# First logits of a graph attention layer: the source terms of three of five groups fetched by GpSimd gathers, two of five looked up by TensorE

## The chip, the core and the metric

The kernel runs on one core of a Trainium2 chip. The metric is the device time of one execution in microseconds. The engines are TensorE (PE), VectorE (DVE), ScalarE (ACT), GpSimd (POOL) and SyncE (SP), which only issues transfers here. The engines run side by side and meet at semaphores.

## The reference

A graph of 3125 nodes and 50000 edges (plus one self loop a node) passes two attention layers, each followed by a residual sum and a layer norm. Only the first layer's logits matter here:

```python
xp = (x @ W).reshape(N, H, C)                       # 3125 x 1024 by 1024 x 1024, H = 4 heads of C = 256
a_src = jnp.einsum('nhc,hc->nh', xp, att_src)       # four numbers a node
a_dst = jnp.einsum('nhc,hc->nh', xp, att_dst)
e = jax.nn.leaky_relu(a_src[src] + a_dst[dst], 0.2) # four logits an edge
```

After them come a softmax over the edges of each destination, the weighted sum of `xp[src]`, and a second layer of the same kind. All in float32.

## The kernel before

The edges are ordered by destination and cut into 391 chunks of 128. A step is one chunk seen by one window of 64 destinations; a chunk that straddles windows has several steps. There are T = 440 steps, NG = 110 groups of U = 4 steps, and NGC = 98 groups of four chunks (source groups). GU = 5 groups make a unit, NU = 22 units.

The stages follow one another: a setup (it orders edges, turns `x`, builds the two small node tables `nt0` for destinations and `as0` for sources as three bfloat16 parts each), the stage of the **first logits**, a scan for the softmax, the weighted sums of the first layer, and the second layer. Each stage is a block, and a block begins when every engine is through with the one before.

The first-logits stage does two things at once. TensorE computes `xp = x @ W`, one node tile a unit (16 products of 128x512, cut into five slices by `SLICES`; each product shows as two instructions), and between the slices it looks up the terms of one group. A look-up of destinations (`look_up`, L949) multiplies a one-hot matrix by `nt0`. A look-up of sources (`look_up_sources`, L959) multiplies the one-hot of the low seven bits of the source by all of `as0`, four chunks by three parts, 12 instructions a group, and VectorE then picks the right column.

VectorE works in turns, one group each (`turn`): it builds the destination one-hots (`onehots`, L1059), compares the sources' low bits (`compare_sources`, L1077) and high bits (L1080), sums the three parts of the looked-up destinations (`reduce`, L1067), multiplies and reduces the looked-up sources into the table `ga` (`pick_sources`, L1089 and L1093), and forms the slopes of a group four turns back (`slopes`, L1071). Once a unit it moves the finished product out of the accumulator (`evict_xp`, L1102). GpSimd adds the source terms to the destination terms (`sums`, L863 and L865) for all groups. ScalarE issues the loads of the one-hots' operands (`lt_bc`, L897, and `low_bc`, L891), SyncE the stores of `xp`.

The order on each engine is written out by hand, in loops over pairs of units; nothing plans it at run time. Two one-hot buffers and two accumulator banks allow TensorE and VectorE to be some two turns apart. GpSimd issues gathers in other stages: four rows of the edge table in the setup, `xp` rows in the weighted sums, and source rows of the second layer, where four gathers make a group and a one-element clear (L1664) marks the group as fetched. All gathers are issued by one helper, L161.

Of the kernel before, what the change touches and what calls it, by code (L numbers as in the profile page):

```python
# [24 lines left out]
F32 = mybir.dt.float32  # L25
# [6 lines left out]
P = 128  # L32
# [27 lines left out]
LAG = 3  # L60
PICK_UNITS = NGC // GU
NO_DST = 8191
# [246 lines left out]
def gnn_kernel(nc, x, src, dst, w0, att_s, att_d, bias, rms_w, w_down, wl, wr, att1, w_up, out):  # L309
# [5 lines left out]
    low_t = nc.dram_tensor("src_low", (T, P), BF16, kind="Internal").ap()  # L315
    xp_t = nc.dram_tensor("xp_table", ((NT - 1) * P + WN, D), F32, kind="Internal").ap()
# [11 lines left out]
    def setup_sem(name):  # L328
        setup_sems.append(nc.alloc_semaphore(name=name))
        return setup_sems[-1]  # L330

    with top:
# [28 lines left out]
        chi = front.enter_context(nc.sbuf_tensor("chi", [P, NGC, U], F32))  # L361
# [3 lines left out]
        s_xp = sem("p1_xp")  # L365
        FIRST_K = 4

        with ExitStack() as ph:  # L370
# [82 lines left out]
            s_all = setup_sem("s_all")  # L453
            s_low = setup_sem("s_low")
# [73 lines left out]
            with nc.Block() as block:  # L528
                @block.gpsimd
                def _(pool):  # L530
# [146 lines left out]
                def _(dve):  # L677
# [62 lines left out]
                    nc.vector.tensor_copy(chi[:].rearrange("p q j -> p (q j)"), psum[:, 5, 0:NGC * U])  # L740
# [62 lines left out]
        with ExitStack() as ph:  # L803
# [8 lines left out]
            low_bc = sb("low_bc", [P, GU, U, P], BF16)  # L812
# [10 lines left out]
            s_bias = sem("p1_bias")  # L823
            s_xe = sem("p1_xe")
            s_xs = [sem(f"p1_xs{i}") for i in range(2)]
            s_lt = [sem(f"p1_lt{i}") for i in range(GU)]
            s_ot = sem("p1_ot")
            s_pg = sem("p1_pg")
            s_at = sem("p1_at")
            s_es = sem("p1_es")  # L830
            s_lg = sem("p1_lg")
            s_hl = sem("p1_onehot_low")
            s_hh = sem("p1_onehot_hi")
            s_hp = sem("p1_looked_up")
            s_hm = sem("p1_chosen")
            s_hd = sem("p1_picked")
# [16 lines left out]
            with nc.Block() as block:  # L853
                @block.gpsimd
                def _(pool):
                    chunks = StepTiles(pool, ctab, "p1_c", U, NGC * U)

                    def sums(g, i, s):
                        cs = chunks.load(g)
                        pool.wait_ge(s_at, g + 1)  # L860
                        pool.wait_ge(s_hd, min(g + 1, NGC) if isinstance(g, int) else g + 1)
                        wait(pool, s_lg, g - 1)
                        nc.gpsimd.tensor_copy(w9[:, bass.ds(g * U, U), H:2 * H], at_dst[:, i, :, H:2 * H])  # L863
                        for j in range(U):
                            last = nc.gpsimd.tensor_tensor(esum[:, s, j], at_dst[:, i, j, 0:H],  # L865
                                                           ga[:, bass.ds(cs[j], 1), :].rearrange("p a n -> p (a n)"), ALU.add)
                        last.then_inc(s_es, 1)

                    def unit(u, r, static):
                        for i in range(GU):  # L870
                            sums(GU * u + i, i, (GU * r + i) % 2)
                    pairs(pool, unit)
# [15 lines left out]
                def _(act):  # L888
                    def load_low(q, i):
                        wait(act, s_hl, q - (GU - 1))  # L890
                        act.dma_start(low_bc[:, i].rearrange("p j e -> p (j e)"),  # L891
                                      low_t[bass.ds(q * U, U), :].rearrange("j e -> (j e)").partition_broadcast(P))\
                           .then_inc(s_lt[i], 16)
# [47 lines left out]
                def _(pe):  # L941
# [12 lines left out]
                    def look_up_sources(q, s):  # L954
                        pe.wait_ge(s_hl, q + 1)
                        wait(pe, s_hm, q - 1)
                        for j in range(U):
                            for k in range(PARTS):
                                last = nc.tensor.matmul(psum[:, 6 + s, j * NT * H:(j + 1) * NT * H], onehot_low[:, s, j, :],  # L959
                                                        as0[:, :, k, :], start=(k == 0), stop=(k == PARTS - 1))  # L960
                        last.then_inc(s_hp, 1)

                    def halves(u, r, n0, n1):
                        if n0 == 0:
                            wait(pe, s_xe, u - 1)
                        for n in range(n0, n1):
                            k, i = divmod(n, 2)
                            if isinstance(u, int) and u == NT - 1:
                                last = nc.tensor.matmul(
                                    psum[WN * i:WN * (i + 1), 2 * r], xT_all[:, u, k, 0:WN],  # L970
                                    w_sb[:, k, i * 512:(i + 1) * 512], start=(k == 0), stop=(k == KD - 1))
                                continue
                            last = nc.tensor.matmul(  # L973
                                psum[:, 2 * r + i], xT_all[:, u, k, :],
                                w_sb[:, k, i * 512:(i + 1) * 512], start=(k == 0), stop=(k == KD - 1))
                        if n1 == 2 * KD:
                            last.then_inc(s_xp, 1)

                    def products(u, r, k0, k1):
                        halves(u, r, 2 * k0, 2 * k1)  # L980
# [68 lines left out]
                def _(dve):  # L1049
                    nc.vector.tensor_copy(w9[:, :, 2 * H], isfirst[:])  # L1050

                    def loaded(i, m):
                        both = m + 1 if not isinstance(m, int) else min(m + 1, -(-(NGC - i) // GU))
                        return 16 * (m + 1) + 16 * both

                    def onehots(g, i, s, m):
                        dve.wait_ge(s_lt[i], loaded(i, m))
# [5 lines left out]
                    def reduce(g, i, s):  # L1063
                        dve.wait_ge(s_pg, g + 1)
                        wait(dve, s_es, g - (GU - 1))
# [3 lines left out]
                    def slopes(g, s):  # L1069
# [4 lines left out]
                    def compare_sources(q, i, s, m):  # L1074
                        dve.wait_ge(s_lt[i], loaded(i, m))
                        wait(dve, s_hp, q - 1)
                        nc.vector.tensor_scalar(onehot_low[:, s].rearrange("p j e -> p (j e)"),  # L1077
                                                low_bc[:, i].rearrange("p j e -> p (j e)"), pidx[:], None,
                                                ALU.is_equal).then_inc(s_hl, 1)
                        nc.vector.tensor_tensor(  # L1080
                            onehot_hi[:, s], bc(iotar[:, 0:NT].unsqueeze(1), [P, U, NT]),
# [1216 lines left out]
```

## Time and profile before

| | |
|---|---|
| median of 3 runs | 2556.16 us (2547.01 to 2560.29) |
| the profiled execution | 2543.71 us, span 2542.0 us |
| mean granted TensorE clock | 0.909 of full speed |
| busy share of the span | PE 73%, DVE 59%, POOL 47%, ACT 39% |
| first-logits stage | 100.9 to 475.6 us from the span's start |
| gathers in the span | 836, 392 of them in the second layer's logits |

The profiled execution is 12.5 us below the median of the runs. The times in the profile are microseconds from the span's start. "Idle before" is the time that an engine stood still just ahead of a group of instructions, and the name behind the arrow is what ended it; "issue" is time for which the profile shows no wait.

### The profile page before, as it was taken

How to read it: one execution, taken by the hardware profiler on the slowest of the kernel's cores; microseconds unless marked ns; L12 is line 12 of the kernel's file. 1: busy time of each engine (PE TensorE's matmuls, PEld its weight loads, DVE VectorE, ACT ScalarE, POOL GpSimd, SP SyncE). 2: the span in 40 equal slices, each digit the busy share in tenths (PEclk: the TensorE clock that was granted, in tenths of full speed). 3: DMA queues.
4: the chain of work that ended last, by engine and by line, in shares of the span. 5: the costliest groups of instructions: out<-in, count | busy, mean ns of one | idle time of the engine just before them, and what ended most of it. 6: DMA issues, size and time to landing. Idle time of an engine off the chain costs nothing. (4 is left out here: it accounts for less than half of the span.)

```text
span 2542.0 us, 51575 instructions
## 1 busy us (share of the span) xinstructions
PE 1860.6 (73%) x12059; PEld 1282.2 (50%) x12060; DVE 1510.0 (59%) x3657; ACT 999.7 (39%) x3133; POOL 1195.9 (47%) x1696
## 2 busy tenths in 40 slices
PE   4899999867777777677588834666666666756688
PEld 3555555335555554455377723555555455645543
DVE  6677777555555555555599813434434434688868
ACT  3100000246665666565567502222222222356666
POOL 1122222146666666565311173465665655168790
PEclk9999999979999999999889967888888888979999
DMA  8344433068888888888799544566666665598847
GB/s 315 98 104 110 108 103 97 33 212 290 290 284 289 292 284 291 282 283 289 228 324 306 194 127 124 165 191 175 177 174 175 184 178 164 174 289 302 307 179 264
DMA packets 254648, 537.32 MB, mean 211 GB/s; under 512 B 40301, under 2 KB 146422, under 8 KB 254510
## 3 DMA queue, kind: packets, MB, share of 16 engines
q0 software_dynamic: 87696, 275.50, 34.1%
q1 hardware_dynamic: 72670, 174.80, 21.0%
q10 hardware_dynamic: 94176, 85.76, 11.3%
q8 instruction: 47, 0.77, 0.1%
q14 instruction: 59, 0.48, 0.1%
HBM read 447.61 MB, written 101.28 MB: 216 GB/s over the span
## 5 line engine op out<-in xcount | busy, mean ns | idle before, releaser
L1248 ACT ACTIVATE wone<-onehot,w 128x64 f32<-128x64 f32 x1760 | 434.4, 334 | 290.9 <-DVE onehot L1294 175.8
L161 POOL DMA_INDIRECT acc<-xl_table,csrc x392 | 394.9, 1007 | 287.9 <-DMA edge_rows<-acc 146.6
L1737 PE MATMUL banks<-acc,onehot_t 128*128 x880 | 265.7, 453 | 272.5 <-ACT onehot_t L1712 144.1
L1265 PE MATMUL banks<-w_sb,wone 128*64 128x256 f32 x2368 | 344.9, 417 | 138.4 <-DVE acc L1290 55.5
L1765 DVE SCALAR_TENSOR_TENSOR prod<-banks,att_relu 128x1024 f32<-128x1024 f32 x110 | 134.7, 1224 | 419.7 <-issue 234.1
L161 POOL DMA_INDIRECT w_sb<-xp_table,isrc x296 | 297.1, 1004 | 178.3 <-PE banks L1268 97.2
L1737 PEld LDWEIGHTS banks<-acc,onehot_t 128*128 128x128 f32 x880 | 185.9, 220 | 339.1 <-issue 306.1
L973 PE MATMUL banks<-w_sb,acc 128*128 128x512 f32 x736 | 342.1, 604 | 0.0
L1290 DVE TENSOR_TENSOR acc<-banks,acc 128x512 f32 x440 | 304.4, 692 | 0.0
L1265 PEld LDWEIGHTS banks<-w_sb,wone 128*64 128x64 f32 x2368 | 180.0, 145 | 193.6 <-issue 79.9
L1289 DVE TENSOR_TENSOR zacc<-banks,zacc 64x9 f32 x440 | 69.4, 158 | 333.2 <-PE banks L1268 189.1
L1742 PE MATMUL banks<-acc,ident 128*128 x880 | 226.4, 403 | 3.4 <-POOL tabs L1664 2.7
L1265 PE MATMUL banks<-rows_c,wone 128*64 128x256 f32 x1152 | 165.6, 415 | 68.3 <-DVE acc L1290 26.6
L1742 PEld LDWEIGHTS banks<-acc,ident 128*128 128x128 f32 x880 | 180.9, 206 | 38.3 <-issue 4.6
L1708 ACT ACTIVATE away<-lt,edge 128x512 f32<-128x512 bf16 x110 | 79.4, 721 | 304.7 <-DMA edge_rows<-acc 183.2
L973 PEld LDWEIGHTS banks<-w_sb,acc 128*128 128x128 f32 x736 | 131.2, 191 | 122.1 <-issue 122.0
L161 POOL DMA_INDIRECT rows_c<-xp_table,isrc x144 | 143.9, 999 | 92.8 <-PE banks L1268 57.0
L1878 POOL TENSOR_TENSOR scan_buf<-rows,w 128x1536 f32<-128x1536 f32 x55 | 151.7, 2777 | 50.6 <-PE banks L1918 33.0
L863 POOL COPY w<-at_dst 128x16 f32 (+1 forms) x110 | 29.9, 272 | 308.5 <-DVE w L1071 268.7
L1918 PE MATMUL banks<-scan_buf 128*64 128x132 f32 x1760 | 126.9, 287 | 62.6 <-DVE acc L1947 33.7
L1268 PEld LDWEIGHTS banks<-w,onehot 128*64 128x64 f32 x880 | 127.0, 145 | 80.9 <-issue 26.2
L1918 PEld LDWEIGHTS banks<-scan_buf 128*64 128x64 f32 x1760 | 100.0, 138 | 89.6 <-issue 39.7
(340 smaller groups left out, 2848.5 us busy)
## 6 DMA issues: line engine op xcount, KB each, us to landing
edge_rows<-acc ACTq DMA_DIRECT2D x440, 128.0 KB
rows<-edge_rows SPq DMA_DIRECT2D x55, 1024.0 KB, 4.9
lt_bc<-local_dst ACTq DMA_DIRECT2D x110, 128.0 KB, 3.5
lt<-local_dst SPq DMA_DIRECT2D x110, 128.0 KB
w<-acc SPq DMA_DIRECT2D x100, 128.0 KB, 4.3
x_table<-y POOLq DMA_DIRECT2D x25, 512.0 KB, 7.0
acc<-x_table SPq DMA_DIRECT2D x25, 512.0 KB, 4.2
low_bc<-src_low ACTq DMA_DIRECT2D x98, 128.0 KB, 4.1
```

The lines of the kernel that those rows point to most:

```text
L161: return self.pool.indirect_dma_start(out, None, table, bass.IndirectOffsetOnAxis(ap=idx, axis=0), bounds_check=self.bound, oob_is_err=False)
L973: last = nc.tensor.matmul(psum[:, 2 * r + i], xT_all[:, u, k, :], w_sb[:, k, i * 512:(i + 1) * 512], start=(k == 0), stop=(k == KD - 1))
L1248: last = nc.scalar.activation(wone[:, s, j, h, :], onehot[:, s, j, :], ACT.Copy, scale=w9[:, bass.ds(g * U + j, 1), h:h + 1].rearrange("p ...
L1265: nc.tensor.matmul(psum[WN * a:WN * (a + 1), j, k * C:(k + 1) * C], wone[:, s, j, h, :], slots[r][:, j, h * C:(h + 1) * C], start=True, st ...
L1268: nc.tensor.matmul(psum[0:WN, 4 + j, 0:W9], onehot[:, s, j, :], w9[:, bass.ds(i, 1), :].rearrange("p a n -> p (a n)"), start=True, stop=Tr ...
L1290: nc.vector.tensor_tensor(av, psum[:, j, :], av, ALU.add).then_inc(s_acc, 1)
L1708: nc.scalar.activation(away[:], lt[:, s].rearrange("p j e -> p (j e)"), ACT.Abs, bias=edge[:, 0:1]).then_inc(s_ab, 1)
L1737: nc.tensor.matmul(psum[:, 4 * s2 + j, 0:XRW], onehot_t[:, s2, j, :], xr[:, bass.ds(ds[j], 1), :].rearrange("p a n -> p (a n)"), start=Tru ...
L1742: last = nc.tensor.matmul(psum[:, 4 * s2 + j, 0:XLW], ident[:], rows[:, bass.ds(ss[j], 1), :].rearrange("p a n -> p (a n)"), start=False, ...
L1765: nc.vector.scalar_tensor_tensor(out=prod[:, s], in0=psum[:, 4 * s:4 * s + 4, 0:HID], scalar=0.0, in1=bc(att_relu[:].unsqueeze(1), [P, U, ...
L1878: nc.gpsimd.tensor_tensor(msg[:, s, :, 0:POOL_HEADS, 0:HD], rows[:, r, :, 0:POOL_HEADS * HD].rearrange("p j (h c) -> p j h c", c=HD), bc(w ...
L1918: last = nc.tensor.matmul(psum[WN * a:WN * (a + 1), bank, c:c + 2 * HS], onehot[:, u, first + j, :], msg[:, s, j, 2 * a:2 * a + 2, :].rear ...
```

## The change

The source term (four float32) of each node is stored to a table in memory during the setup, in two parts, by SyncE. Of every five source groups of the first 95, the third and the fifth are still looked up by TensorE and picked by VectorE (38 groups); the other 57 and the last three (60 in all) are fetched by GpSimd with one gather a chunk, 128 rows of 16 bytes, straight into `ga`. Behind every gather GpSimd clears a spare buffer of 128x256 elements. Two groups later, when a group's four gathers have landed, a one-element clear marks it: the mark raises the count of fetched groups, by two where the next group is one that TensorE looks up. GpSimd fetches the first group at the end of the setup. VectorE takes over GpSimd's adds and copy (`logits`) and waits, before them, for the count that the group's last chunk needs. TensorE's product slices are cut at whole pairs of products. ScalarE loads the sources' low bits for the two groups only. The semaphores of the stage are cleared behind it, since there are more of them now.

```diff
 LAG = 3
+PICKS = (2, 4)
 PICK_UNITS = NGC // GU
+PICKED = [q for q in range(PICK_UNITS * GU) if q % GU in PICKS]
+APART = 256
+FETCHED = [q for q in range(NGC) if q not in PICKED]
+NPICK = len(PICKED)
...
+    as_t = nc.dram_tensor("a_src_table", (NP, H), F32, kind="Internal").ap()
...
+        apart = front.enter_context(nc.sbuf_tensor("apart", [P, APART], F32))
+        EARLY = 1
...
+        def fetch_sources(pool, turns):
+            gather = PoolGather(pool, N, bound)
+            for p in turns:
+                if p >= 2:
+                    gather.wait(s_ga[p % 2], 64 * (p // 2))
+                    q = FETCHED[p - 2]
+                    gather.wait(s_fetched, q)
+                    gather.wait(s_apart, min(p, len(FETCHED)) * U)
+                    nc.gpsimd.memset(tick[:, q:q + 1], 0).then_inc(s_fetched, 2 if q + 1 in PICKED else 1)
+                if p < len(FETCHED):
+                    for c in range(FETCHED[p] * U, (FETCHED[p] + 1) * U):
+                        gather.rows_of(ga[:, c, :], as_t, csrc[:, c:c + 1]).then_inc(s_ga[p % 2], 16)
+                        spaced = p * U + c % U
+                        gather.wait(s_apart, spaced)
+                        gather.wait(s_fetched, FETCHED[p - 1] if c % U == 0 and p >= 2 else 0)
+                        nc.gpsimd.memset(apart[:], 0.0).then_inc(s_apart, 1)
+            return gather
...
@@ setup block, GpSimd @@
+                    pool.wait_ge(s_csrc, 1)
+                    pool.wait_ge(s_as, 32)
+                    fetch_sources(pool, range(EARLY))
...
@@ setup block, SyncE @@
+                    as_rows = as_t.rearrange("(t p) h -> p t h", p=P)
+                    with nc.allow_non_contiguous_dma(reason="four words a node"):
+                        for i, tiles in enumerate((slice(0, HALF), slice(HALF, NT))):
+                            sp.wait_ge(s_all, i + 1)
+                            sp.dma_start(as_rows[:, tiles, :], a_all[:, tiles, 0:H]).then_inc(s_as, 16)
                     sp.wait_ge(s_et, 16)
+                    sp.wait_ge(s_as, 32)
...
@@ first-logits block, GpSimd: sums and its loop go @@
+                    fetch_sources(pool, range(EARLY, len(FETCHED) + 2))
...
@@ ScalarE @@
                     def unit(u, r, static):
                         for i in range(GU):
+                            if i % 2 == 0 and i // 2 < 2 and static < PICK_UNITS:
+                                load_low(u, i // 2)
                             load_lt(GU * u + i, i)
-                            if GU * static + i < NGC:
-                                load_low(GU * u + i, i)
...
@@ TensorE @@
-                    SLICES = ((0, 3), (3, 6), (6, 9), (9, 12), (12, 16))
+                    SLICES = ((0, 2), (2, 4), (4, 6), (6, 7), (7, 8))
 
                     def unit(u, r, static):
-                        for i, (n0, n1) in enumerate(SLICES):
+                        for i, (k0, k1) in enumerate(SLICES):
                             look_up(GU * u + i, i, (GU * r + i) % 2)
-                            if GU * static + i < NGC:
-                                look_up_sources(GU * u + i, (GU * r + i) % 2)
-                            halves(u + 1, 1 - r, n0, n1)
+                            if i in (1, 3) and static < PICK_UNITS:
+                                look_up_sources(u, i // 2)
+                            products(u + 1, 1 - r, k0, k1)
...
@@ VectorE; slopes goes, reduce no longer waits for s_es @@
+                    def logits(g, i, s, picks):
+                        cs = chunks.load(g)
+                        dve.reg_alu(last_group, chunks.regs[U - 1], 2, ALU.logical_shift_right)
+                        dve.reg_alu(group_of, last_group, 0, ALU.max)
+                        dve.wait_ge(s_at, g + 1)
+                        wait(dve, s_hd, picks)
+                        dve.wait_ge(s_fetched, dve.snap(group_of, min_val=0, max_val=NGC - 1) + 1)
+                        for j in range(U):
+                            last = nc.vector.tensor_tensor(esum[:, s, j], at_dst[:, i, j, 0:H],
+                                                           ga[:, bass.ds(cs[j], 1), :].rearrange("p a n -> p (a n)"), ALU.add)
+                        last.then_inc(s_es, 1)
+                        nc.vector.tensor_copy(w9[:, bass.ds(g * U, U), H:2 * H], at_dst[:, i, :, H:2 * H])
                         dve.wait_ge(s_es, g + 1)
                         nc.vector.scalar_tensor_tensor(out=w9[:, bass.ds(g * U, U), 0:H], in0=esum[:, s], scalar=SLOPE,
                                                        in1=esum[:, s], op0=ALU.mult, op1=ALU.max).then_inc(s_lg, 1)
...
                         for i in range(GU):
-                            turn(u, r, i, static)
+                            turn(u, r, i, isinstance(u, int), isinstance(u, int) and u == 0)
+                            if i in (0, 2) and static < PICK_UNITS:
+                                compare_sources(u, i // 2)
+                            if i == 0 and static <= PICK_UNITS and not (isinstance(u, int) and u == 0):
+                                pick_sources(u - 1, 1)
                             if i == 1:
                                 evict_xp(u, r, LOOP[0] if m is None else m)
+                            if i == 3 and static < PICK_UNITS:
+                                pick_sources(u, 0)
...
@@ between this stage and the next @@
+            nc.clear_and_free_semaphores(first_sems)
```

`load_low`, `look_up_sources`, `compare_sources` and `pick_sources` keep their work and take a unit `u` and `n` (0 or 1, for the groups at places 2 and 4) in place of a group number; the sources' look-ups use one accumulator bank in place of two, and a look-up waits until the one before has been multiplied.

## Rows read from the trace of the kernel before

**Rows 1.** Busy time by stretch (windows), first-logits stage; the first line names the columns
```profile
core 0: us, PE busy (x) PEld busy (x) DVE busy (x) ACT busy (x) POOL busy (x), PEclk, DMA share, GB/s
...
100.90:475.60 374.70, 374.70 (x2322) 196.31 (x2321) 270.13 (x736) 13.92 (x15) 99.35 (x550) 1.00 0.39 101
```

**Rows 2.** Timeline, TensorE's look-ups and products: start us, us, engine line op, count
```profile
259.99 0.25 PE L949 MATMUL banks<-nt,onehot_t 128*128 x4
...
260.64 2.80 PE L973 MATMUL banks<-w_sb,acc 128*128 128x512 f32 x6
...
263.28 0.25 PE L949 MATMUL banks<-nt,onehot_t 128*128 x4
...
448.85 0.25 PE L949 MATMUL banks<-nt,onehot_t 128*128 x4
...
448.95 2.82 PE L973 MATMUL banks<-w_sb,acc 128*128 128x512 f32 x6
...
451.61 0.25 PE L949 MATMUL banks<-nt,onehot_t 128*128 x4
```

**Rows 3.** Waits of VectorE in this stage: us in total, times, longest
```profile
DVE at_dst L1067 <- PE banks L949: 61.1, 73, 3.0
...
DVE picked L1089 <- PE banks L959: 30.0, 78, 0.4
```

**Rows 4.** Groups by line in this stage, then two lines' instructions (duration ns min/median/max)
```profile
L959 PE MATMUL banks<-as,onehot_low 128*128 128x100 bf16 x1176 | 69.6, 207 | 0.0
...
L1093 DVE TENSOR_REDUCE ga<-picked 128x400 f32 (+1 forms) x98 | 85.1, 868 | 12.0 <-DVE picked L1089 2.6
...
L1089 DVE TENSOR_TENSOR picked<-banks,onehot_hi 128x400 f32<-128x400 f32 x98 | 56.1, 573 | 30.0 <-PE banks L959 30.0
...
L1071 DVE SCALAR_TENSOR_TENSOR w<-esum x110: 155/165/175, 113.1 to 476.8; 128x16 f32 x80, 128x16 f32<-128x16 f32 x30
...
L142 DVEq TENSOR_LOAD <-tabs x138: 339/344/1123, 527.3 to 2428.9; - x138
```

**Rows 5.** GpSimd: groups by line over the span, then the second layer's gathers in time
```profile
L161 POOL DMA_INDIRECT acc<-xl_table,csrc x392 | 394.9, 1007 | 287.9 <-DMA edge_rows<-acc 146.6 <-issue 122.2 <-remote 12.7
...
L476 POOL MEMSET acc<- 128x1024 f32 x1 | 0.9, 941 | 0.0
...
L477 POOL MEMSET ident<- 128x128 f32 x1 | 0.2, 194 | 0.0
...
1627.37 1.01 POOL L161 DMA_INDIRECT acc<-xl_table,csrc  x1 [0.30 <-issue]
...
1628.38 0.09 POOL L1664 MEMSET tabs<- 1x1 int32 x1
...
1628.68 1.01 POOL L161 DMA_INDIRECT acc<-xl_table,csrc  x1 [0.21 <-issue]
```

**Rows 6.** GpSimd's copy and VectorE's compares: durations, then one meeting in time
```profile
L863 POOL COPY w<-at_dst x110: 191/200/491, 103.5 to 473.6; 128x16 f32 x80, 128x16 f32<-128x16 f32 x30
...
L1077 DVE TENSOR_SCALAR onehot_low<-low_bc,pidx x98: 342/346/373, 97.1 to 433.6; 128x512 bf16<-128x512 bf16 x98
...
144.90 0.35 DVE L1077 TENSOR_SCALAR onehot_low<-low_bc,pidx 128x512 bf16<-128x512 bf16 x1
...
144.99 0.48 POOL L863 COPY w<-at_dst 128x16 f32 x1 [2.09 <-DVE w L1071]
...
145.16 0.25 DVE L1080 TENSOR_TENSOR onehot_hi<-iotar,chi 128x100 f32<-128x100 f32 x1
```

**Rows 7.** The end of the setup in time, and a load of the stage (page, DMA issues)
```profile
77.44 0.35 ACT L596 ACTIVATE w<-banks 128x32 f32<-128x32 f32 x3 [0.70 <-PE banks L648]
...
91.34 0.60 DVE L791 CAST tabs<-banks 1x440 int32<-1x440 f32 x1
...
92.25 8.80 PE L984 MATMUL banks<-w_sb,acc 128*128 128x512 f32 x16 [2.18 <-PEq L528]
...
lt_bc<-local_dst ACTq DMA_DIRECT2D x110, 128.0 KB, 3.5
```

More of the change, by code:

```diff
@@ L330, in setup_sem, with first_sem @@
         return setup_sems[-1]
+    first_sems = []
+    def first_sem(name):
+        first_sems.append(nc.alloc_semaphore(name=name))
+        return first_sems[-1]
     with top:
@@ L365, in gnn_kernel @@
         s_xp = sem("p1_xp")
-        FIRST_K = 4
+        s_ga = [sem(f"p1_ga{i}") for i in range(2)]
+        s_fetched = sem("p1_fetched")
+        s_apart = sem("p1_apart")
+        apart = front.enter_context(nc.sbuf_tensor("apart", [P, APART], F32))
+        EARLY = 1
+        FIRST_K = 4
+        def fetch_sources(pool, turns):
[15 more added lines that the diff above has]
+            return gather
         with ExitStack() as ph:
@@ L821, in gnn_kernel @@
             assert NB == 4 and KEPT + 8 < NU and GU * NU == NG
-            s_bias = sem("p1_bias")
+            s_bias = first_sem("p1_bias")
             s_xe = sem("p1_xe")
             s_xs = [sem(f"p1_xs{i}") for i in range(2)]
[L826 to L836, printed above, removed]
+            s_lt = [first_sem(f"p1_lt{i}") for i in range(GU)]
+            s_low = [first_sem(f"p1_low{i}") for i in range(2)]
+            s_ot = first_sem("p1_ot")
+            s_pg = first_sem("p1_pg")
+            s_at = first_sem("p1_at")
+            s_es = first_sem("p1_es")
+            s_lg = first_sem("p1_lg")
+            s_hl = first_sem("p1_onehot_low")
+            s_hp = first_sem("p1_looked_up")
+            s_hm = first_sem("p1_chosen")
+            s_hd = first_sem("p1_picked")
             s_vd = sem("scan_v")
@@ L855, in _ @@
                 def _(pool):
[L856 to L872, printed above, removed]
+                    fetch_sources(pool, range(EARLY, len(FETCHED) + 2))
                 @block.sync
@@ L960, in look_up_sources, with products @@
                                                         as0[:, :, k, :], start=(k == 0), stop=(k == PARTS - 1))
                         last.then_inc(s_hp, 1)
-                    def halves(u, r, n0, n1):
-                        if n0 == 0:
+                    def products(u, r, k0, k1):
+                        if k0 == 0:
                             wait(pe, s_xe, u - 1)
-                        for n in range(n0, n1):
-                            k, i = divmod(n, 2)
-                            if isinstance(u, int) and u == NT - 1:
+                        for k in range(k0, k1):
+                            for i in range(2):
+                                if isinstance(u, int) and u == NT - 1:
+                                    last = nc.tensor.matmul(
+                                        psum[WN * i:WN * (i + 1), 2 * r], xT_all[:, u, k, 0:WN],
+                                        w_sb[:, k, i * 512:(i + 1) * 512], start=(k == 0), stop=(k == KD - 1))
+                                    continue
@@ L1103, in evict_xp, with turn @@
                                                 bias_bc[:], ALU.add).then_inc(s_xe, 1)
-                    def turn(u, r, i, static):
-                        g, first, last = GU * u + i, GU * static + i, static == NU
-                        s, s1 = (GU * r + i) % 2, (GU * r + i - 1) % 2
+                    def turn(u, r, i, static, first=False, last=False):
+                        g = GU * u + i
                         if not last:
-                            onehots(g, i, s, u)
-                        if first < NGC:
-                            compare_sources(g, i, s, u)
-                        if first >= 1 and not (last and i > 0):
-                            reduce(g - 1, (i - 1) % GU, s1)
-                        if 1 <= first <= NGC:
-                            pick_sources(g - 1, s1)
-                        if first >= 1 + LAG:
-                            slopes(g - 1 - LAG, (GU * r + i - 1 - LAG) % 2)
+                            onehots(g, i, (GU * r + i) % 2, u)
+                        if not (first and g < 1) and not (last and i > 0):
+                            reduce(g - 1, (i - 1) % GU, (GU * r + i - 1) % 2)
+                        if not (first and g < 1 + LAG):
+                            k = i - 1 - LAG
+                            done = 2 * (u if k >= 0 else u - 1) + sum(k % GU >= i for i in PICKS)
+                            if static:
+                                done = min(done, NPICK)
+                            logits(g - 1 - LAG, k % GU, (GU * r + k) % 2, done)
                     def unit(u, r, static):
@@ L1134, in _ @@
                     for i in range(LAG + 1):
-                        turn(NU, NU % 2, i, NU)
+                        turn(NU, NU % 2, i, True, last=True)
                         if i == 1:
```

79 lines of the change are left out of this document (36 added, 43 removed).

## The prediction

> **What bounds the kernel now.** I read the busy time by stretch first, then the instructions in time order, then the waits. The first-logits stage runs from 100.9 to 475.6 us. In it TensorE is busy for all of its 374.7 us at a granted clock of 1.00, VectorE for 270.1 and GpSimd for 99.4 [rows 1]. The reader should see there that only TensorE has no gap. Time order says what a turn (one group of four steps) costs: from look-up to look-up 3.29 us where the group's sources are looked up too (259.99 to 263.28), and 2.76 us where they are not (448.85 to 451.61), with the same six product instructions in both, 2.80 and 2.82 us [rows 2]. A source look-up of one group is therefore worth 3.29 - 2.76 = 0.53 us of TensorE. VectorE's waits name TensorE: 61.1 us for the destination look-ups and 30.0 us for the source look-ups [rows 3]. So TensorE sets the pace, VectorE follows within a turn, and GpSimd's adds are hidden.
>
> **The change, part by part.** The sum is made against the profiled execution (2543.7 us), which lies 12.5 us below the median of the runs, 2556.2. I carry differences, not levels, over to the median.
>
> TensorE. Of 98 source groups 38 stay (19 units, two each) and 60 go. The 1176 look-up instructions [rows 4] become 456. That takes 60 x 0.53 = 31.8 us from an engine without gaps: 374.7 - 31.8 = 342.9 us. The product slices are cut differently (4, 4, 4, 2, 2 products in place of 3, 3, 3, 3, 4), with the same sum.
>
> VectorE. A group that is no longer looked up frees it of two compares (0.26 us from start to start, 0.25 the second [rows 6]), a product of 0.57 and a reduction of 0.87 [rows 4], about 1.9 us where starts overlap: 60 x 1.9 = 114 us. It takes over GpSimd's work for all 110 groups: four adds, a copy, a register load. That costs at most 5 x 0.165 (its smallest instruction in this stage) + 0.34 (a register load) = 1.17 us a group [rows 4], and nothing where it sits in the 91 us in which VectorE waits today [rows 3]. I take 0.75, nearer to the upper end, since the loads and waits stand in one queue: 82 us. Result 270 - 114 + 82 = 238 us, still below TensorE. What is new is what stands behind these adds: before each, VectorE waits until GpSimd's count of fetched groups has arrived, and in its queue behind that wait are the next one-hots, for which TensorE waits. If GpSimd is late, both others are.
>
> GpSimd. It gets 60 x 4 gathers, 240 clears of 256 elements and 60 one-element marks, all in a fixed order and free of any wait for the consumers. The stage of before shows no gather. The nearest rows are the second layer's: 1.01 us each, with a gap of 0.30 before the next one that does not grow when a mark of 0.09 stands in it (gather ends 1628.38, mark, next gather 1628.68) [rows 5]. Clears of 128 and 1024 elements took 0.194 and 0.941 us [rows 5], so one of 256 is 0.30 by interpolation, which just fills that gap. I take it as hidden there: 4 x 1.01 + 4 x 0.30 + 0.09 = 5.33 us a group. The first group is fetched before the stage, 59 are left: 314 us from 92.25 (the stage's first instruction [rows 7]), so to 407. Alone, GpSimd would be early: with TensorE as the bound the stage would end near 445.
>
> Now the two engines beside each other. GpSimd's copy takes 0.20 us, but up to 0.49 [rows 6]. In time order the long ones are those that meet VectorE's compares: the copy that begins at 144.99 takes 0.48 and ends 0.06 after the second of the compares that run over it (144.90 and 145.16) [rows 6]. So a GpSimd instruction stands still while a compare or copy of VectorE runs. The reverse is scarcely shown: the compares reach 0.373 at most, against 0.346 [rows 6], beside GpSimd instructions of 0.2 us; none of them ever met a gather. With the change GpSimd works nearly without a gap, and VectorE brings it 110 + 38 compares of 0.26 us and 110 small copies of about 0.10 (an estimate, below the 0.165): 38.5 + 11 = 49.5 us. If the two exclude each other, this time is added to GpSimd's chain: 407 + 49.5 = 456. On top comes each change of hands, 258 of them. Bounds: none (the copy above ended 0.06 after the compare) and 0.30 (the gap before a gather is paid anew [rows 5]), so 0 to 77 us; I take 0.10, nearer to the row that shows a collision, 26 us: 482. By the row alone, with no price for a change of hands, the time would be 26 us lower. The Trainium skill, "SBUF — State Buffer", section "Who interferes with whom", goes further: a VectorE compare in its fast mode and a GpSimd instruction contend for one port pair, "whoever issues first gets the shared pair for the whole instruction", and the other stands still, the writing of a gather's descriptors included; by that rule compares would wait out gathers too. The trace agrees in one direction (0.48 for 0.20); the other no run here shows yet.
>
> Then the end: the last gather has to land (3.5 us for a broadcast load of this stage [rows 7]) and one or two groups' logits follow, 2 us: 487.5. Today the last logits instruction starts at 476.8 [rows 4]. That is +10.5.
>
> Ahead of the stage, the source table is stored in two parts, the second after 77.8 (last logits copy of ScalarE), and GpSimd's first four gathers and clears wait for it; the stage begins when VectorE is through at 91.94 [rows 7]. 77.8 + 3.5 + 5.3 = 86.6 fits in; the store has rows of 16 bytes and may take 5 us more. 0 to +5 us, taken +1. The clearing of semaphores behind the stage: between the setup and this stage, where one stands now, 91.94 to 92.25, 0.3 us pass [rows 7]; +0.5. ScalarE's queue carries 60 loads less. SP's gets the two table stores, and behind them only the end of the setup; 0.
>
> Sum: +10.5 + 1.5 = +12 us, 2556 on the profiled execution, **2568 us** on the median. TensorE's gain is then lost because the stage waits for GpSimd.
>
> **The rivals.**
>
> A. No exclusion between gathers and compares. GpSimd ends at 407, VectorE at 238 us of work keeps up, TensorE stays the bound: -31.8, +1.5 ahead and between, +2 for turns that no longer have even length: -28, 2528 us. For it: no compare was ever long (0.373), and gathers elsewhere hold 1.01. Against it: the copies of 0.49, and elsewhere no such compares run beside gathers.
>
> B. Gathers are held up by compares, but change of hands costs nothing: 482 - 26 = 456, end 461.5, -15.5 + 1.5 = -14, 2542 us. For it: 0.06 us after the compare. Against: 49.5 us is then spread over instructions five times as long as the copy.
>
> C. On the other side: the clear does not hide in the gap before a gather but adds to it. A gather then costs 1.01 + 0.30 + 0.30 = 1.61; 59 x (6.44 + 0.09) = 385 us, to 477, and 483 with the end: +8 without any collision, +57 with all of the 49.5. I price it at +30, 2586 us. It decides from 1.58 us a gather on: 59 x (4 x 1.58 + 0.09) = 378 brings the end to 476. For it: the mark that hid was a third as long. Against: the gap is the same 0.30 with and without it.
>
> That the change does not do what it says I leave out: TensorE's 720 instructions do go.
>
> **How the numbers follow.** Forecast 0.45, A 0.25, B 0.14, C 0.16. Within 0.5% (12.8 us, about what a measurement of this kernel can tell from no change) lie 2543 to 2569. The forecast's own range goes from 2550 to 2600 (change of hands 0.03 to 0.22), split 0.05 faster, 0.18 same, 0.22 slower; A gives 0.24 and 0.01 same; B 0.08 and 0.06; C 0.02 same and 0.14 slower. Together faster 0.37, same 0.27, slower 0.36. Low end 2519 (A with 9 us more), high end 2600.
>
> **What would show it.** TensorE: 456 source look-ups and gaps in a stage that had none, with VectorE's one-hots as releaser; in A no gaps. VectorE: long waits ahead of the adds, released by GpSimd's marks, and compares or copies well above 0.35 us. GpSimd: gathers above 1.01 on the mean and no idle time until the stage's end; at 1.33 from gather to gather and done near 407 the forecast is wrong and A right; at 1.6 with undisturbed gathers C is right. If VectorE's own work is far above 238 us, the forecast is wrong in a way that I have not listed.

## The result, and the profile after

The changed kernel takes 2566.0 us (median of 12 runs), the kernel before 2552.5 on the same chip: a ratio of 1.0065, 95% interval 1.0043 to 1.0087. That is 13.6 us slower; 12 had been forecast. The profiled execution of the changed kernel took 2557.83 us, with a span of 2556.1. The first-logits stage accounts for all of it: its last logits instruction starts at 491.9 instead of 476.8 us [rows 4]. The time came out as forecast, but two of the four terms that make it up did not, and behind them stood a limit that the forecast knew nothing of.

Busy times of the changed kernel over the stretch of [rows 1] (columns: PE, PEld, DVE, ACT, POOL, granted clock, DMA share, GB/s):

```profile
100.90:475.60 374.70, 354.70 (x1585) 168.73 (x1583) 236.98 (x1009) 13.92 (x15) 302.92 (x501) 0.98 0.31 81
```

Two rows answer to [rows 4]: TensorE's source look-ups (count, busy us, mean ns, idle before), and VectorE's logits (duration ns min/median/max, first and last start):

```profile
L990 PE MATMUL banks<-as,onehot_low 128*128 128x100 bf16 x456 | 27.6, 210 | 7.3 <-DVE picked L1124 6.2 <-issue 1.1
...
L1108 DVE SCALAR_TENSOR_TENSOR w<-esum x110: 174/176/302, 112.4 to 491.9; 128x16 f32 x80, 128x16 f32<-128x16 f32 x30
```

TensorE had no gap there before; now it has: besides the 7.3 us of this row, its destination look-ups wait 14.2 us for VectorE's one-hots. VectorE fell from 270.1 to 237.0 us in this stretch, where 238 had been worked out; but the changed stage runs 16 us beyond the stretch, to 492. GpSimd is the engine that rose. Its timeline (start us, us, engine, line, operation, idle before and its releaser) shows how:

```profile
259.38 1.01 POOL L166 DMA_INDIRECT ga<-a_src_table,csrc  x1 [0.57 <-POOL tabs L393]
260.43 0.31 POOL L400 MEMSET apart<- 128x256 f32 x1
260.90 1.01 POOL L166 DMA_INDIRECT ga<-a_src_table,csrc  x1 [0.15 <-POOL apart L400]
261.90 0.33 POOL L400 MEMSET apart<- 128x256 f32 x1
262.40 1.01 POOL L166 DMA_INDIRECT ga<-a_src_table,csrc  x1 [0.17 <-POOL apart L400]
263.40 0.33 POOL L400 MEMSET apart<- 128x256 f32 x1
263.89 1.01 POOL L166 DMA_INDIRECT ga<-a_src_table,csrc  x1 [0.16 <-POOL apart L400]
264.90 0.33 POOL L400 MEMSET apart<- 128x256 f32 x1
265.36 0.09 POOL L393 MEMSET tabs<- 1x1 int32 x1
266.02 1.00 POOL L166 DMA_INDIRECT ga<-a_src_table,csrc  x1 [0.57 <-POOL tabs L393]
```

A group takes 266.02 - 259.38 = 6.64 us, without a wait for any other engine (6.73 on the mean over the stage, which has a few longer steps). A clear does not fill the gap of 0.30 that [rows 5] had in front of a gather: 0.33 of clear and 0.16 of gap make 0.49, so a gather follows the one before after 1.50 us and not after 1.31. The mark (L393) starts 0.13 after the clear that it waits for, and 0.57 us pass behind it; in [rows 5] a mark that waited for nothing did not lengthen the gap at all. Here it lengthens a group by 6.64 - 4 x 1.50 = 0.64.

GpSimd's gathers and VectorE's destination compares over the stage (duration ns min/median/max, first and last start), and VectorE's longest waits (us, times, longest):

```profile
L166 POOL DMA_INDIRECT ga<-a_src_table,csrc x238: 1003/1006/1131, 84.7 to 487.4; - x119
...
L1086 DVE TENSOR_SCALAR onehot_t<-lt_bc,pidx x110: 322/350/590, 95.8 to 476.9; 128x512 bf16<-128x512 bf16 x110
```

```profile
DVE esum L1103 <- POOL tabs L393: 62.7, 24, 5.5
DVE at_dst L1093 <- PE banks L980: 34.3, 25, 3.2
```

The gathers keep to 1.006 us at the median; of the 112 that run beside a one-hot compare of VectorE, 8 take more than 1.05, 1.131 at most. A clear beside a compare took up to 0.486 instead of 0.326. It is chiefly the compares that are held up, to 0.59 us; the longest in [rows 6] was 0.373. And VectorE now waits 62.7 us for GpSimd's marks, which did not exist before; its wait for destination look-ups fell from 61.1 [rows 3] to 34.3 us.

### The profile page after: what moved, and what is told of

Read it like the earlier page. It is cut to its first block and busy times, and to the rows that moved or that the text cites. A ratio compares the mean times of both kernels' runs of the same rounds, so it can differ in the third digit from the quotient of the medians.

```text
span 2556.1 us, 50540 instructions
## 1 busy us (share of the span) xinstructions
PE 1840.7 (72%) x11339; PEld 1252.6 (49%) x11340; DVE 1483.4 (58%) x3968; ACT 1000.0 (39%) x3133; POOL 1420.0 (56%) x1685
## 5 line engine op out<-in xcount | busy, mean ns | idle before, releaser
L1306 PE MATMUL banks<-w_sb,wone 128*64 128x256 f32 x2368 | 338.2, 412 | 142.4 <-DVE acc L1331 46.1
L1004 PE MATMUL banks<-w_sb,acc 128*128 128x512 f32 x736 | 347.3, 616 | 0.0
L166 POOL DMA_INDIRECT ga<-a_src_table,csrc x240 | 242.7, 1011 | 85.2 <-POOL tabs L393 32.4
```

The lines of the kernel that those rows point to most:

```text
L166: return self.pool.indirect_dma_start(out, None, table, bass.IndirectOffsetOnAxis(ap=idx, axis=0), bounds_check=self.bound, oob_is_err=False)
L1004: last = nc.tensor.matmul(psum[:, 2 * r + i], xT_all[:, u, k, :], w_sb[:, k, i * 512:(i + 1) * 512], start=(k == 0), stop=(k == KD - 1))
L1306: nc.tensor.matmul(psum[WN * a:WN * (a + 1), j, k * C:(k + 1) * C], wone[:, s, j, h, :], slots[r][:, j, h * C:(h + 1) * C], start=True, st ...
```

## The experiments

Two theories stood against each other first. T: GpSimd's own chain sets the stage, with clears and marks that add to it. X: VectorE's compares and the changes of hands lengthen that chain, as the forecast had it. Every run is compared with runs of the kernel before on the same chip.

**More compares (e4).**

```
+ nc.vector.tensor_scalar(twice[:, s], lt[:, i], pidx[:], None, ALU.is_equal)
  nc.vector.tensor_scalar(onehot_t[:, s], lt[:, i], pidx[:], None, ALU.is_equal)
```

> The changed kernel with each destination one-hot compare of the stage done a second time, into a spare tile: 110 more compares on VectorE. Rival X (compares lengthen GpSimd's chain): 110 times 0.36 us, about 40 us more, near 2606 us, and a group of GpSimd's near 7.3 us. Theory T: the group stays at 6.64 us, the 110 compares fit into the 62.7 us that VectorE waits for GpSimd's marks, and the time is within 8 us of the changed kernel's 2566 us.

Measured: ratio 1.0080 (1.0051 to 1.0110), which overlaps the changed kernel's own. The gathers did not notice:

```profile
L166 POOL DMA_INDIRECT ga<-a_src_table,csrc x239: 1002/1002/1141, 84.6 to 489.8; - x120
```

The last one starts at 489.8 instead of 487.4, in a stage that began 1.4 us later: GpSimd's chain became 1.0 us longer, where X asked for about 40. X falls.

**TensorE's term alone (e5).** The kernel before, with the source look-ups of 54 groups cut to one matmul of 12 (the rest of their source terms is left out).

```
- for j in range(U):
-     for k in range(PARTS):
+ for j in range(1 if cut else U):
+     for k in range(1 if cut else PARTS):
```

> The kernel before, with 1 of 12 look-up matmuls issued in 54 of its groups, the rest left out (so the logits are not the reference's): this is TensorE's term of the forecast by itself, with nothing added on GpSimd. If TensorE alone bounds the stage, 54 groups by 0.53 us are won, 28.6 us, and the time is near 2524 us. If VectorE's own chain of compares, copies and logits is close behind, less is won, 10 us or under.

Measured: ratio 0.9903 (0.9869 to 0.9937), 23.5 us by the medians. Most of the 28.6 us is there to be won, if nothing else is put in TensorE's way.

**Without clears, and with three a group (e1, e2).** T's test of its own terms.

```
  gather.rows_of(ga[:, c, :], as_t, csrc[:, c:c + 1])
- nc.gpsimd.memset(apart[:], 0.0)      # e1: all four; e2: the fourth of a group
```

> The changed kernel without the spare clears: the same 240 gathers by GpSimd, the same 456 look-ups left to TensorE. Theory T (GpSimd's own chain sets the stage: the clear does not hide in the gap in front of a gather, and the mark that waits for the last clear costs a further 0.64 us a group): without clears a gather follows the one before it after 1.31 us, a group takes about 5.3 us instead of 6.64, GpSimd is done near 407 to 417, TensorE becomes the bound, the stage ends near 445, and the time is about 2525 us, some 40 below the changed kernel and 28 below the kernel before. Rival X (VectorE's compares and changes of hands lengthen GpSimd's chain, the term of the forecast): the gathers themselves are stretched beyond 1.1 us, a group stays above 5.9 us, and no more than 15 us are won against the changed kernel.

> The changed kernel without the clear behind the fourth gather of a group, so that the mark finds the last clear long complete. Theory T: three steps of 1.50 us and one of 1.31 us, and the mark's extra time gone: about 5.8 us a group, 50 us less on GpSimd than the changed kernel, so that GpSimd is done near 434 and the time is near 2530 us. If the mark costs its 0.6 us with or without a fresh clear in front of it, a group takes 6.45 us, and the time is near 2555 us. Rival X: the collisions stay where the three clears stay, a group takes 6.3 us or more, and the time is at best some 15 us below the changed kernel.

Measured: e1 1.1012 (1.0969 to 1.1056), 258 us slower than the kernel before; e2 1.0505 (1.0449 to 1.0561), 128 us slower. Neither theory had that. T's part on GpSimd came nearly true (it had 407 to 417, and 434): the last gather of e1 starts at 420.9, that of e2 at 438.8. But the last logits start at 729.6 and 602.0. VectorE's waits in e1, then in e2, tell where the time is:

```profile
DVE at_dst L1088 <- remote: 183.4, 9, 52.5
DVE at_dst L1088 <- issue: 106.8, 5, 50.3
```

```profile
DVE at_dst L1095 <- remote: 116.9, 30, 7.2
```

"Remote" and "issue" mean that no instruction of the profile explains the end of the wait. This instruction (L1093 in the changed kernel) waits for TensorE's destination look-ups alone; there the two came to 1.8 and 4.2 us. TensorE's and GpSimd's timeline of e1 shows the other half:

```profile
333.39 1.00 POOL L166 DMA_INDIRECT ga<-a_src_table,csrc  x1 [0.21 <-issue]
...
334.69 0.99 POOL L166 DMA_INDIRECT ga<-a_src_table,csrc  x1 [0.30 <-issue]
334.92 1.01 PE L999 MATMUL banks<-w_sb,acc 128*128 128x512 f32 x1 [1.21 <-issue]
...
337.73 1.01 PE L999 MATMUL banks<-w_sb,acc 128*128 128x512 f32 x1 [1.80 <-issue]
...
340.51 1.01 PE L999 MATMUL banks<-w_sb,acc 128*128 128x512 f32 x1 [1.78 <-issue]
```

Products that wait for nothing come 2.8 us apart; in [rows 2] six of them take 2.80. The granted clock was 0.50 there (300 to 400 us), the lower of its two levels, 1.2 GHz, after TensorE had been busy for 28.6 of the 100 us before; it explains 1.01 us for one, not the 1.8 between two. As soon as the gathers are over, TensorE is busy without a gap again. So the clears are no idle ballast: with gathers that follow one another too closely, other engines are held up. The next question was what "too closely" means.

**The clear's length, its width, and the mark (e_clear_128, e7, e6).**

```
- APART = 256
+ APART = 128                                              # e_clear_128
- nc.gpsimd.memset(apart[:], 0.0)
+ nc.gpsimd.memset(apart[0:1, :], 0.0)                     # e7
- nc.gpsimd.memset(tick[:, q:q + 1], 0).then_inc(s_fetched, ...)
+ nc.gpsimd.memset(apart[:], 0.0).then_inc(s_fetched, ...)  # e6: the fourth clear is the mark
```

> The changed kernel with spare clears of 128 elements: a clear of about 0.22 us, and 0.39 us from the end of a gather to the start of the next, between the 0.30 us of the run without clears and the 0.49 us of the changed kernel. If 0.39 us are enough, GpSimd's chain is 0.1 us a gather shorter, about 25 us in all, and the time is 20 to 25 us below the changed kernel. If they are not, VectorE's waits for look-ups long done by TensorE come back (they were 117 us with one close pair of gathers a group and 290 us with all of them close), and the time is 100 us or more above the changed kernel.

> The changed kernel whose clears write 256 elements of one partition instead of 128 partitions. If the time between two gathers is what counts, the clear takes as long as before, and the time is that of the changed kernel within 8 us. If the clear's write to all partitions is what counts (something that it has to wait behind), the stage falls back towards that of the run without clears, 100 us or more above the changed kernel.

> The changed kernel in which the clear behind the fourth gather of a group carries the mark itself (its increment tells VectorE that the group before has landed), so that the mark's own instruction, its wait for the last clear and the 0.57 us behind it go, while every gather keeps a clear in front of it. Theory T (GpSimd's chain sets the stage): four steps of 1.50 us, about 6.05 us a group instead of 6.64, GpSimd done near 449 instead of 488, level with TensorE's products and look-ups (near 445), and a time some 33 us below the changed kernel and 20 us below the kernel before. Rival X (collisions with VectorE set GpSimd's pace) or a VectorE or TensorE chain that is close behind: under 12 us won against the changed kernel.

Measured: e_clear_128 1.0017 (0.9987 to 1.0047); e7 1.0064 (1.0037 to 1.0091), the changed kernel's ratio; e6 1.0141 (1.0104 to 1.0178). So the clear counts as time, not as a write to 128 partitions. And the gap between two gathers is not what decides: with the shorter gap of 0.39 us VectorE's "remote" waits were 3.3 us, with e6's 0.49 everywhere they were 35.6:

```profile
DVE at_dst L1095 <- remote: 35.6, 14, 4.4
```

e6's GpSimd was through at 452, as T had said, and the last logits came at 504.7 all the same. What orders these runs, roughly, is the mean distance of the gathers, from the first of the stage to the last over their 235 intervals, (487.4 - 91.78) / 235 = 1.68 us for the changed kernel:

| kernel | a gather every, us | "remote" + "issue" waits of this instruction, us | last logits at, us | ratio |
|---|---|---|---|---|
| e4 | 1.69 | 0 + 6.0 | 494.1 | 1.0080 |
| changed | 1.68 | 1.8 + 4.2 | 491.9 | 1.0065 |
| e7 | 1.67 | 11.6 + 7.9 | 489.2 | 1.0064 |
| e9 (below) | 1.61 | 3.9 + 7.9 | 476.4 | 1.0010 |
| e_clear_128 | 1.57 | 3.3 + 13.5 | 482.3 | 1.0017 |
| e6 | 1.52 | 35.6 + 2.3 | 504.7 | 1.0141 |
| e2 | 1.48 | 116.9 + 7.0 | 602.0 | 1.0505 |
| e1 | 1.40 | 183.4 + 106.8 | 729.6 | 1.1012 |

From 1.57 us on the two waits sum to 6 to 20 us, without an order among these runs; below it they rise steeply. In e1 the 1.40 contains pauses; most steps are 1.31.

e_clear_128 won about 12 us against the changed kernel and not the 20 to 25 expected. GpSimd's chain did become 25 us shorter, but the last logits come 20 us after the last gather (462.0), and VectorE waits only 2.2 us for marks: here something other than GpSimd ended the stage, and what it was is not shown.

**Rate or gap (e9).** The gathers of a group close together, and the pause behind them.

```
- gather, clear, gather, clear, gather, clear, gather, clear, mark
+ mark, clear, clear, gather, gather, gather, gather
```

> The changed kernel with its clears moved: the four gathers of a group follow one another without a clear (0.30 us apart), and two clears stand behind the mark, so that a group still takes about 6.5 us. Theory R (what counts is how many gathers GpSimd issues over a few groups, not the gap between two of them): VectorE's waits for look-ups long issued stay under 15 us, and the time is within 15 us of the changed kernel, where all three close pairs a group would be harmless. Theory G (each close pair of gathers holds the other engines up, as one close pair a group seemed to): three close pairs a group cost more than the one did, so that the time is more than 100 us above the changed kernel.

Measured: 1.0010 (0.9991 to 1.0029). Its timeline:

```profile
259.15 1.00 POOL L166 DMA_INDIRECT ga<-a_src_table,csrc  x1 [0.35 <-issue]
260.46 1.00 POOL L166 DMA_INDIRECT ga<-a_src_table,csrc  x1 [0.30 <-issue]
261.76 1.00 POOL L166 DMA_INDIRECT ga<-a_src_table,csrc  x1 [0.31 <-issue]
263.07 1.00 POOL L166 DMA_INDIRECT ga<-a_src_table,csrc  x1 [0.30 <-issue]
264.10 0.09 POOL L393 MEMSET tabs<- 1x1 int32 x1
264.41 0.76 POOL L399 MEMSET apart<- 128x256 f32 x2 [0.21 <-POOL tabs L393]
265.52 1.00 POOL L166 DMA_INDIRECT ga<-a_src_table,csrc  x1 [0.35 <-issue]
```

Three close pairs in every group do no harm where a group takes 6.37 us. R stands, G falls: a close pair by itself was not what made e2 slow. The run also bears T out: the last gather starts 15.5 us earlier than in the changed kernel (471.9), and the last logits 15.4. One rival to the mean distance stays untested: every run from 1.57 us on has one step of about 2.0 us or more in each group, at the mark, and e6, e2 and e1 have no such regular pause. Whether the mean distance counts or the pause, no run of this stage separates.

**Rows or instructions (e11).** e1 with half the rows in each gather.

```
- gather.rows_of(ga[:, c, :], as_t, csrc[:, c:c + 1])
+ gather.rows_of(ga[0:64, c, :], as_t, csrc[0:64, c:c + 1])
```

> The run without clears again, but each gather fetches the rows of 64 partitions instead of 128 (the other half of the source terms is left out, and set to zero once in the setup). Theory D (the rows that GpSimd's gathers put up per microsecond are what must be kept down): half the rows at no more than 1.4 times the rate of instructions stay below the 82 rows a microsecond that the clears of 128 elements showed to be harmless, VectorE's waits for look-ups long issued stay under 15 us, and the time is level with the kernel before or up to 28 us below it, since TensorE becomes the bound. Theory I (the number of gather instructions counts): the stage is as slow as without clears, 200 us or more above the kernel before.

Measured: 1.1041 (1.1013 to 1.1070), as slow as e1. A gather of 64 rows still takes 0.95 us, and VectorE waits as before:

```profile
DVE at_dst L1089 <- remote: 208.6, 5, 64.0
```

So it is not the rows that they fetch, nor their bytes. D falls. But the DMA packets of GpSimd's queue (packets, MB, share of the DMA engines; 100 to 400 us) did not become fewer with the rows; e1, then this run:

```profile
q0 software_dynamic: 6873, 0.45, 5.9%
...
q0 software_dynamic: 6944, 0.24, 2.9%
```

With 214 and 218 gathers that is 32 packets a gather in both. The run does not tell the number of gather instructions from the number of their packets.

**The second layer (e8).** There the kernel before has gathers at 1.31 us too, and the same sign. ScalarE's waits, and one of them in time (TensorE's look-up, the last gather of a long run of them, and ScalarE's copy of the look-up):

```profile
ACT w L1702 <- remote: 164.6, 26, 40.7
```

```profile
1514.25 2.89 PE L1742 MATMUL banks<-acc,ident 128*128 x8
...
1550.03 1.01 POOL L161 DMA_INDIRECT acc<-xl_table,csrc  x1 [0.30 <-issue]
...
1551.17 0.20 ACT L1702 ACTIVATE w<-banks 128x32 f32<-128x32 f32 x1 [40.74 <-remote]
```

The look-up is through by 1517.1; ScalarE gets to read it at 1551.17, when GpSimd's run of gathers ends: 64 gathers from 1467.3 on, 1.31 us apart without a pause. Later, in runs of up to 16 gathers, the longest of these waits is 8.8 us.

```
  gather.rows_of(rows[:, c % RINGC, :], xl_t, csrc[:, c:c + 1])
+ nc.gpsimd.memset(apart6[:], 0.0)      # the fourth of a group carries the mark
```

> The kernel before, with nothing changed in the first logits, but with a clear of 256 elements behind each gather of the second layer's logits, the fourth of a group carrying the mark. There the gathers follow one another after 0.30 us already, and ScalarE waits 154 us for look-ups that TensorE has issued (24 times, up to 40.7 us). If those waits come from the gathers' closeness, they fall below 40 us, GpSimd's 392 gathers cost 0.19 us more each (75 us, most of it inside the waits that go), and the time is level with the kernel before or up to 40 us below. If they have another cause, they stay, and the time is 40 to 75 us above it.

Measured: 0.9478 (0.9444 to 0.9511), 133 us faster than the kernel before, far beyond what either side expected. "Remote" is gone from ScalarE's waits for the look-ups, and none of the others is longer than 8.8 us:

```profile
ACT w L1709 <- PE banks L1749: 80.8, 31, 8.8
ACT w L1709 <- issue: 55.0, 46, 2.7
```

From 1500 to 2050 us GpSimd is busy for 482.9 us instead of 316.2, TensorE for 416.2 instead of 339.0, at a granted clock of 0.96 instead of 0.82. GpSimd's first gather starts at 1455.3 and its last at 2053.4, one every 1.53 us, and the long waits are gone. Before, the gathers lay between 1467.3 and 2152.6, one every 1.75 us on the mean, and the waits were there. So a mean over a whole stage does not decide: what hurt there were the runs at 1.31 us without a pause. In e8 up to 113 gathers follow one another at 1.5 us without one, and do no harm.

**Fewer groups, and both (e10, b2).** If GpSimd must not go faster, it must get less.

```
- PICKS = (2, 4)
+ PICKS = (1, 3, 4)      # three of five groups stay with TensorE, in two banks and two slots
```

> The change with two of five groups fetched by GpSimd instead of three (41 groups instead of 60), and three of five left to TensorE's look-ups in two PSUM banks and two slots; clears of 256 elements and marks as in the changed kernel. Theory T (GpSimd's 6.7 us a group set the stage): 41 groups take about 275 us and are hidden behind TensorE, whose stage gets 41 times 0.53 us = 22 us shorter; the time is 15 to 22 us below the kernel before and 30 to 40 below the changed kernel. Rival: the hand-overs between TensorE and VectorE or the gathers' hold on VectorE's compares set the stage, and less than 8 us are won against the kernel before.

> The same two of five groups, and the clears of 256 elements between the gathers of the second layer's logits with the fourth carrying the mark. If the two parts add up: the second layer's 5.2% (some 133 us) and 15 to 22 us of the first logits, a ratio of 0.94 to the kernel before. If the two of five win nothing, 0.948.

Measured: e10 0.9929 (0.9894 to 0.9964), 15.6 us faster than the kernel before; b2 0.9398 (0.9360 to 0.9435), 153 us faster: both parts add up. In e10 GpSimd's last gather starts at 361.0, TensorE is busy for nearly the whole stretch again (356.3 of the 357.5 us to the end of the stage; the rest of the stretch belongs to the next one), and the last logits start at 458.2 instead of 476.8:

```profile
100.90:475.60 374.70, 370.36 (x1901) 184.11 (x1900) 287.89 (x1168) 15.98 (x19) 212.37 (x350) 1.00 0.37 90
```

## Why the prediction came out as it did

**TensorE, -31.8 us: right as far as the runs show.** The look-up instructions fell to 456, and e5 shows 23.5 us (16 to 33) for 54 groups, against 28.6 by the same 0.53. e10's 41 groups gave 15.6 us of 21.7. The 342.9 us themselves can't be read in the changed kernel: there TensorE has gaps, and it was busy for 354.7 us of the stretch at a clock of 0.98.

**VectorE, 238 us: near.** The 237.0 us leave out what falls behind 475.6. Over its whole stage VectorE is busy for 246.6 us (91.7 to 492.1), against 273.7 before (92.0 to 477.1): 27 us less, where 32 had been worked out. The adds (59.1 us) and copies (25.2) cost about the 82 that had been put; the destination compares grew by 6 us.

**GpSimd without collisions, 5.33 us a group: wrong, in two steps.** "One of 256 is 0.30 by interpolation, which just fills that gap. I take it as hidden there": the clear took 0.33, and behind it came a gap of 0.16, so that 0.19 a gather was added, 4 x 0.19 x 59 = 45 us in all. And the mark, taken over from a place where it waited for nothing, here waits for the clear just before it: 0.64 a group where 0.09 had been put, 59 x 0.55 = 32 us. What was looked up was a mark in a gap; the wait ahead of it was not priced.

**Collisions, +49.5 and +26 us on GpSimd: wrong.** The gathers kept to 1.006 us at the median, and 110 more compares (e4) made GpSimd's chain 1.0 us longer. The row with the copy of 0.48 us [rows 6] was read rightly for a copy and carried over wrongly to gathers. The rule of the Trainium skill, "SBUF — State Buffer", section "Who interferes with whom", by which compares and gathers would wait out one another, agrees with this trace mainly on one side: compares go up to 0.59 us, while gathers reach 1.131 at most.

**The sum.** From 91.8 to 488.4 GpSimd took 82 us more than 59 x 5.33 = 314.5: 45 + 32 = 77 us of clears and marks, and some 5 in single longer steps. They stood where 75.5 us of collisions had been put, so GpSimd ended its last gather at 488.4 and not at 482; the end behind it took 3.4 us instead of 5.5, and the stage began 1.6 us early instead of 1 late (the first gather, which waits for both table stores, starts at 81.5: the stores cost nothing extra). Two wrong steps with nearly the same sum gave the right time; that was luck. By the prediction's own signs ("at 1.6 with undisturbed gathers C is right") it was rival C that came true in kind: clears that add, and gathers all but undisturbed. Its prices did not: 1.50 us a gather and not 1.61, and a mark of 0.64 and not 0.09; together 1.66 a gather. C without collisions was +8 us, measured are 13.6. The forecast's other signs (gaps in TensorE, VectorE's waits for marks, compares above 0.35 us) came true as well, but they follow from any GpSimd that is late; only the length of the gathers told the two apart. One of its chances has no place in its own range: the 0.05 for "faster" needs less than 2543 us, and the range begins at 2550.

**What no case had.** Rival A priced a stage without collisions at 2528 us, with gathers 1.33 us apart. The runs that came near that pace (e1, e2) lost 258 and 128 us: TensorE's gain can't be had at it. With 59 groups at the closest harmless distance measured, 1.57 us, GpSimd needs 59 x 4 x 1.57 = 371 us, more than the 342.9 that TensorE was to need. No spacing that was run made three of five groups faster than the kernel before; two of five fit.

## What to carry to other kernels

A cost that is "hidden in a gap" must be read where the same instruction with the same wait stands in that gap; a mark that waits for the instruction before it is another thing than a mark that waits for nothing. Where GpSimd issues gathers without pause, look at the other engines for long waits that no instruction ends ("remote", "issue"): the remedy here was to make GpSimd slower, and it was worth 5% in a stage that nobody had touched. When an engine that takes over work becomes the bound, give it less rather than drive it faster.

## What the runs showed of the hardware

- With gathers by GpSimd that follow one another closely enough and without a pause, other engines stand still. In the first-logits stage, with mean distances of 1.57 us and more, VectorE's unexplained waits came to 6 to 20 us, none longer than 3.2; at 1.52 they were 37.9 us, at 1.48 123.9, at 1.40 290, with single waits up to 52.5. Bursts of four at 1.31 are harmless if a pause follows; half the rows change nothing. In the second layer, with longer rows, a run of 64 gathers at 1.31 us brought waits of 21 and 41 us, and 1.53 throughout brought no long ones. Whether the pace or a regular pause decides in the first-logits stage stays open.
- What exactly is held up stays open. The rows show that a look-up that TensorE had finished reached ScalarE 34 us late (1517.1 to 1551.17), that VectorE waits up to 64.0 us (e11) with nothing in the profile to end it, and that products without a wait start 2.8 us apart. In the second layer the longest wait ends with the run of gathers; in e1 one of 50.3 us ends at 326.53 while the gathers go on. Which part of the chip passes these on was not settled; no run here separates TensorE's supply of instructions from the signals that it sends.
- A clear in front of a gather costs its own time less 0.14: 0.33 of clear raises the step from 1.31 to 1.50 us, 0.22 to 1.39. Behind a mark that had to wait, the next gather comes 0.57 us later instead of 0.17.
